# First self-attention of a decoder: sums of weights on two 64-column tiles, values behind the projection, a third buffer of weights

## What was changed

The weights get a third buffer, whose padding GpSimd zeroes as well. The matmul that sums the weights, one for each pair of batches with both heads as 128 columns of stationary data, becomes two, each with one head's 64 columns, which write partitions 0 to 63 and 64 to 127. TensorE's program has the values of g-1 behind the scores of g+1 and the projection of g-2, and VectorE makes the weights of g+1 ahead of the division of g-1.

```diff
-    a = [... for o in (33152, 29568)]
+    a = [... for o in (33152, 29568, 37240)]
...
-        nc.gpsimd.memset(a[1][:, :, :, T:TP], 0.0).then_inc(*padded.next())
-        pool.wait_ge(padded.handle, padded.at(8))
+        for i in (1, 2):
+            nc.gpsimd.memset(a[i][:, :, :, T:TP], 0.0).then_inc(*padded.next())
+        pool.wait_ge(padded.handle, padded.at(9))
...
             for j in range(J):
-                m = nc.tensor.matmul(c.ps[:, 6 + g % 2, NT + 2 * j:NT + 2 * j + 2],
-                                     a[g % 2][:, j].rearrange("p r t -> p (r t)"), half[:, :, 0], start=True, stop=True)
+                for r in range(2):
+                    m = nc.tensor.matmul(c.ps[r * TP:(r + 1) * TP, 6 + g % 2, NT + 2 * j:NT + 2 * j + 2],
+                                         a[g % 3][:, j, r], half[:, :, 0], start=True, stop=True)
             m.then_inc(*summed.next())
...
         for g in range(GH + 2):
             if g < GH:
                 sums(g)
-            if 1 <= g <= GH:
-                weigh(g - 1)
             if g + 1 < GH:
                 scores(g + 1)
             if g >= 2:
                 out(g - 2)
+            if 1 <= g <= GH:
+                weigh(g - 1)
             if g < GH:
                 spread(g)
...
         def weights(g):
             dve.wait_ge(squared.handle, squared.at(g + 1))
-            if g >= 2:
-                dve.wait_ge(weighed.handle, weighed.at(g - 1))
-            nc.vector.tensor_tensor(a[g % 2][:, :, :, 0:T],
+            if g >= 3:
+                dve.wait_ge(weighed.handle, weighed.at(g - 2))
+            nc.vector.tensor_tensor(a[g % 3][:, :, :, 0:T],
...
         for g in range(GH + 1):
             if g < GH:
                 invert(g)
+            if g + 1 < GH:
+                weights(g + 1)
             if g >= 1:
                 divide(g - 1)
-            if g + 1 < GH:
-                weights(g + 1)
```

More of the change, by code:

```diff
@@ L406, in l0_attention @@
     square = [c.at(32256 + 448 * i, NT) for i in range(2)]
-    a = [c.at(o, J * 2 * TP).rearrange("p (j r t) -> p j r t", j=J, r=2) for o in (33152, 29568)]
+    a = [c.at(o, J * 2 * TP).rearrange("p (j r t) -> p j r t", j=J, r=2) for o in (33152, 29568, 37240)]
     yT = [c.at(34048 + 1024 * i, 1024).rearrange("p (r b t) -> p r b t", r=2, b=B) for i in range(2)]
@@ L542, in _ @@
         copied(pe, NB - 1)
-        pe.wait_ge(padded.handle, padded.at(8))
+        pe.wait_ge(padded.handle, padded.at(9))
         pe.wait_ge(gate_exp.handle, gate_exp.at(4))
@@ L584, in weigh @@
                                      v[h * TP:h * TP + T, j, g * HD:(g + 1) * HD],
-                                     a[g % 2][h * TP:h * TP + T, j, :, 0:T], start=True, stop=True)
+                                     a[g % 3][h * TP:h * TP + T, j, :, 0:T], start=True, stop=True)
             m.then_inc(*weighed.next())
@@ L727, in divide @@
                     rnorm.rearrange("p r (h j t) -> p h j r t", h=2, j=J)[:, h], ALU.mult).then_inc(*y_in.next())
-        dve.wait_ge(padded.handle, padded.at(8))
+        dve.wait_ge(padded.handle, padded.at(9))
         weights(0)
```

## What the kernel has to compute

```python
k = jnp.repeat(k, R, axis=2); v = jnp.repeat(v, R, axis=2)     # R = 2
qk = jnp.einsum('bthd,bshd->bhts', q, k) * scale
a = qk ** DEG                                                  # DEG = 2
gate = logG[:, :, :, None] - logG[:, :, None, :]
a = jnp.where(causal, a * jnp.exp(gate), 0.0)
norm = jnp.sum(a, axis=-1) + 1e-06
y = jnp.einsum('bhts,bshd->bthd', a, v)
y = y / jnp.transpose(norm, (0, 2, 1))[..., None]
...
return y.reshape(B, T, H * R * D) @ Wc + bc
...
x = _layernorm(x + _L0_attn_ref(x, ...), axis=-1)
```

## Baseline

| what | value |
|---|---|
| time, median of 3 runs | 1672.33 us (1667.32 to 1672.77) |
| span of the profiled execution | 1666.3 us |
| TensorE busy (matmul) | 1627.4 us, 98% of the span |
| VectorE, ScalarE, GpSimd busy | 67%, 45%, 14% |
| chain of work that ended last, TensorE's share | 89% |
| loop of the first self-attention, sums of group 0 to the last projection | 72.9 to 136.4 us |

### Profiler output for the unedited kernel

How to read it: one execution, slowest core, us unless ns; L and a number is a source line. 1 busy time by engine, 2 the same in 40 slices (tenths; PEclk the granted TensorE clock), 3 DMA queues, 4 the chain that set the end, 5 groups by cost and what they waited for, 6 DMA issues and landing times.

```text
span 1666.3 us, 35653 instructions
## 1 busy us (share of the span) xinstructions
PE 1627.4 (98%) x15234; PEld 1104.8 (66%) x15234; DVE 1113.9 (67%) x1974; ACT 749.9 (45%) x1297; POOL 239.1 (14%) x428
## 2 busy tenths in 40 slices
PE   9999999999999899999999999999999999999998
PEld 5575367777755666655377777764566767777765
DVE  3735899999566763266899999435445289999623
ACT  2223366666413641144366666312444366666411
POOL 0011300000010313011200000010455000000030
PEclk9999999999999999999999999999999999999999
DMA  8302020000040011051020000050300220000010
GB/s 280 86 13 83 1 78 2 2 2 2 2 187 1 2 59 40 1 133 48 1 97 2 2 2 2 4 240 0 64 1 1 114 89 2 2 2 2 2 44 11
DMA packets 35522, 71.10 MB, mean 43 GB/s; under 512 B 25359, under 2 KB 29775, under 8 KB 31433
## 3 DMA queue, kind: packets, MB, share of 16 engines
q1 hardware_dynamic: 35240, 68.71, 12.6%
q10 hardware_dynamic: 126, 0.11, 0.0%
HBM read 68.36 MB, written 0.46 MB: 41 GB/s over the span
## 4 chain that ended last, share of the span: by engine, by line
PE 89%; DVE 6%; ACT 2%; POOL 1%; issue 1%; DMA 1%; SPq 0%; DVEq 0%; POOLq 0%; ACTq 0%
PE ps L1122 14%; PE ps L1135 14%; PE ps L1035 13%; PE ps L1501 9%; PE ps L361 9%; PE ps L946 3%; PE ps L2599 3%; PE ps L1150 3%; PE ps L528 2%; PE ps L1961 2%; PE ps L956 1%; POOL arena L1795 1%; PE ps L2626 1%; PE ps L982 1%; PE ps L967 1%
## 5 line engine op out<-in xcount | busy, mean ns | idle before, releaser
L1236 ACT ACTIVATE arena<-ps,softmax_stats 128x1500 f32<-128x1500 f32 x168 | 253.8, 1511 | 193.0 <-DVE softmax_stats L1317 190.8
L1135 PEld LDWEIGHTS ps<-arena,ctx_pos 125*64 125x64 f32 x4608 | 222.3, 137 | 58.4 <-issue 55.4
L1122 PE MATMUL ps<-ident,arena 64*125 64x64 f32 x4032 | 239.1, 271 | 1.9 <-ACT arena L1236 1.6
L1135 PE MATMUL ps<-arena,ctx_pos 125*64 125x128 f32 (+1 forms) x4608 | 240.5, 262 | 0.0
L1122 PEld LDWEIGHTS ps<-ident,arena 64*125 64x125 f32 x4032 | 226.8, 185 | 17.0 <-issue 13.5
L1035 PE MATMUL ps<-ctx_feat,arena 64*128 64x500 f32 x1008 | 230.5, 590 | 0.0
L1243 ACT COPY arena<-ps 125x512 f32<-125x512 f32 x336 | 172.5, 600 | 77.9 <-PE ps L1122 77.9
L1315 DVE TENSOR_REDUCE softmax_stats<-ps 128x1 f32<-128x500 f32 x252 | 170.6, 678 | 49.0 <-PE ps L1035 48.6
L361 PE MATMUL ps<-arena 128*128 128x256 f32 x736 | 174.7, 383 | 3.5 <-DVE arena L1630 1.2
L1328 DVE TENSOR_SCALAR arena<-arena,softmax_stats 128x1500 f32<-128x1500 f32 x168 | 168.3, 1002 | 5.9
L1501 PE MATMUL ps<-x_feat,arena 128*128 128x448 f32 (+1 forms) x416 | 167.9, 549 | 1.2 <-DVE arena L1613 1.2
(11 more groups left out here) (324 smaller groups left out, 1931.7 us busy)
## 6 DMA issues: line engine op xcount, KB each, us to landing
ctx_pos<-in_ctx SPq DMA_DIRECT2D x1, 2688.0 KB
arena<-in_L1f_gate SPq DMA_DIRECT2D x1, 2304.0 KB, 12.1
arena<-in_L1f_up SPq DMA_DIRECT2D x1, 2304.0 KB, 17.0
arena<-in_L1f_down SPq DMA_DIRECT2D x1, 2304.0 KB, 7.8
arena<-in_L0a_Wq SPq DMA_DIRECT2D x1, 2048.0 KB, 10.9
arena<-in_L0a_Wc SPq DMA_DIRECT2D x1, 2048.0 KB, 18.8
arena<-in_L0x_Wq SPq DMA_DIRECT2D x1, 2048.0 KB, 9.9
arena<-in_L0x_Wo SPq DMA_DIRECT2D x1, 2048.0 KB, 8.3
```

What stands on the lines that cost most here:

```text
L1122: m = nc.tensor.transpose(c.ps[0:LP, turn_bank(i, k, r), n * 64:(n + 1) * 64], probs[i % 2][e][rows, l * LP:(l + 1) * LP], c.ident[rows, r ...
L1135: m = nc.tensor.matmul(y[r * 64:(r + 1) * 64, lo:hi], c.ctx_pos[:, j, l, e, :], pT[i % 2][:, lo // 64:hi // 64, LT * e + l, :], start=(l = ...
L1236: nc.scalar.activation(probs[i % 2][e].rearrange("p (k l) -> p k l", k=3), sc[e], ACT.Exp, bias=low[:, i % 4, e:e + 1], accum_out=total[:, ...
```

## Expected

The prediction took TensorE as the loop's limit, busy 30.0 of 30.0 us, a pass being 7.58 us of work. Terms of -0.3 - 1.0 + 1.75 = +0.4 us gave no measurable change: 1672.5 us, between 1668 and 1677 us.

## On the chip

The kernel needs nearly the same time, 0.49% less.

| what | before | changed kernel |
|---|---|---|
| time, median | 1668.28 us (9 runs, 1665.77 to 1674.08) | 1662.35 us (9 runs, 1657.85 to 1663.70) |
| ratio | 1 | 0.9951, 95% interval 0.9933 to 0.9969 |
| span of the profiled execution | 1666.3 us | 1661.9 us |
| loop: first sums to first statistics of the norm | 72.88 to 135.54 = 62.66 us | 72.87 to 129.27 = 56.40 us |

The changed kernel is faster by 0.49%, 5.9 us between the medians. The stage ahead of the loop is untouched: the first sums start at the same time, within 0.01 us.

What follows compares the result with a forecast made beforehand.

Steps and rivals of the forecast that it cites:

- a sum of +0.4 us: Whole change: -0.3 us first passes, -1.0 us sums, +1.75 us loop end; no measurable change, chance 0.79 within 0.3%.
- the split sums at 0.85 us: Sums in the loop: 16 instructions take 0.85 us, 0.13 less a group, 1.0 us gained over 8 groups.
- sums at 0.5 us: Fast side: sums would gain 3.8 us in place of 1.0, about 1670 us; faster by over 0.3%, chance 0.11.
- the new order takes none of TensorE's work away: Loop: values behind the projection or a third buffer leave the 7.58 us of work a pass, only fill gaps.
- 0.3 us in the first passes: Start of the loop: new order or third buffer fills gaps, some 0.3 us gained.
- 0.4 and 1.35 us of waiting for the division: Loop's end: last projection waits about 1.35 us, the one before about 0.4 us; 1.75 us lost.
- a danger from the new waits at the end: Loop's end: idle time halves the clock, last projection takes 3.65 us more; 1677.5 us with slower norm; slower, chance 0.10.

## Review

### Why the prediction was wrong

The forecast was no change: 1672.5 us against 1672.3 us of before, from a sum of +0.4 us. The kernel became 5.9 us faster (0.49%), at 1662.35 us. The other 4 us between the forecast and the measured time are its starting point: the kernel before had a median of 1672.3 us in the three runs that the forecast started from, 1668.3 us in nine, and 1666.5 us in 52 later ones.

**The main cause.** The sums over the keys got cheaper. They stream only two columns, so what they cost is nearly all the loading of their weights. Split over two column halves that alternate, they take 0.56 us a group in place of 0.98, though there are 16 instructions in place of 8. Over 8 groups that is 3.4 of the 5.9 us, and it is the whole of the loop's gain: at full clock the loop takes 59.75 us in the kernel before, 56.41 us with the sums alone split, and 56.40 us with the whole change. With the order and the third buffer alone it took 60.24 us, and the time did not move (ratio 1.0012, 0.9994 to 1.0031). The 59.75 us are those of a kernel before with filler matmuls, 59.85 us less 0.1 us for the fillers.

**The term that was mis-sized.** The prediction put the split sums at 0.85 us, since the scores, also 16 instructions with 64 columns of weights on alternating halves, took 0.92 us. But those stream 112 columns, and the estimate left nearly all of that time in. The same form of weights with two columns took 0.56 us. So the gain of the term was 3.4 us and not 1.0. The prediction named sums at 0.5 us as its way to the fast side, which was nearer; but even so it came only to about 1670 us, 2.3 us under its starting point, less than half of what was measured.

**The two ways in which a half-wide load is cheaper.** With the two halves used one after the other, four pairs each, the sums took 0.82 us; in alternation 0.56 us. So narrower loads alone give 0.16 of the 0.42 us, and the alternation the other 0.26. The median weight load of the sums takes 192 ns at 128 columns and 138 ns at 64 in the traces, 54 ns less. The Trainium skill ("TensorE: Matmul & The Clock Gate", LDWEIGHTS) has the load go by the number of columns, P / 1.2 ns; 64 columns fewer would be an estimated 53 ns by it, and the trace agrees. The same page (Part 3, The mechanism) says that a weight load overlaps running matmuls only where the row group differs. Here all 128 rows are in use in every one of these instructions, and still alternating column halves runs at 35 ns an instruction against 51 ns, so the trace does not agree, and the measurement decides: between different column halves part of the loading is hidden as well. Whether it is hidden behind the other half's load or behind its matmul, no run here separates.

**The step that was left out.** The prediction held that the new order takes none of TensorE's work away. It does: behind the values, which work on half of the rows, the spread, which does too, takes 0.77 us and not 0.95. Behind split sums the scores, both on half of the columns, take 0.82 us and not 0.92; behind whole sums they stayed at 0.92 us. That is 0.28 us a pass. The reverse shows at the end of the loop: before, the last values stood directly behind a spread and took 0.88 us, and in the changed kernel, behind a projection, they take 1.10 us. The Trainium skill ("TensorEngine Tiling (Array Packing)", Key Properties) says that a change of the tiling mode (into how many parts the array is cut by rows and columns) drains TensorE. The traces agree in direction: the pass of the kernel before changes its mode five times (sums whole, values on row halves, scores on column halves, projection whole, spread on row halves), that of the changed kernel three times.

**The steps that were right.** The prediction gave the new order 0.3 us in the first passes. With the sums alone split, in the old order, TensorE waits 0.35 us for the weights ahead of the third sums; in the changed kernel this wait is gone. The last values now stand between the last two projections, and the prediction gave 0.4 and 1.35 us of waiting for the division, 1.75 us in all. The trace has 0.49 and 1.26 us, 1.75 us in all. These waits also cancel what the order wins, as the loop at 56.40 us is no shorter than with the sums alone split. With only the last values put back ahead of the last projection but one, the loop fell to 54.87 us; the time, 1660.2 us, does not tell it from the 1660.6 us of the changed kernel over 21 runs.

**The rest is the clock, and its cause is open.** Of the loop's 62.66 us in the profiled execution of before, 2.9 us came from the clock at its lower level (1.2 GHz) from 76 to 83 us. That belongs to that execution: none of the seven other traces has the lower level in the loop, and at full clock the loop is 59.75 us. Over all runs the mean granted clock was 0.9932 before (52 runs) and 0.9950 with the change (21 runs). Among the runs of one and the same kernel 0.001 of mean clock goes with 1.4 us, so this is an estimated 2.5 us, give or take 1.5 by the scatter of the runs. With 3.35 us of loop it makes 5.9 us, the measured difference. The other way round, the mean times of the two kernels brought to the same clock are 3.9 us apart, near the loop's 3.35 us. The prediction looked at the clock only as a danger from the new waits at the end; the granted clock there was 1.00 (120 to 134 us). Whether the change raises the clock, and how, is not settled: filling TensorE's gaps ahead of the loop and in its first pass with matmuls that nobody reads, the one explanation that was tried, did nothing (mean clock 0.9924, 1667.4 us).

### What to carry to other kernels

Where a matmul streams only a few columns its cost can be mostly the weight load, and splitting the stationary side into column halves that alternate can beat fewer, wider instructions (here 16 in 0.56 us against 8 in 0.98 us); take the size from what the array does with few columns, not from a row that streams over a hundred. Put instructions that use the array in the same halves next to each other, and look at the last pass of the pipeline by itself: the same order that wins 0.28 us a pass lost 1.75 us at the end. Read the granted clock of every run before a difference below half a per cent is given to the code.

### What the runs showed of the hardware that was not expected

The mean granted clock went with the form of the sums in every kernel that was run:

| sums | kernel | mean clock | runs | median us |
|---|---|---|---|---|
| whole | before | 0.9932 | 52 | 1666.5 |
| whole | order and buffer alone | 0.9932 | 12 | 1668.6 |
| whole | before, gaps filled | 0.9924 | 12 | 1667.4 |
| split | whole change | 0.9950 | 21 | 1660.6 |
| split | last values ahead | 0.9943 | 10 | 1660.2 |
| split | halves one after the other | 0.9954 | 10 | 1662.1 |
| split | sums alone split | 0.9984 | 5 | 1657.1 |

The loop is under 4% of the program, and the places where the clock stood at its lower level lay in other stages in all traces but that of before. They change from one profiled execution to the next, though some come back: near 1080 us in five of the eight traces, near 1140 us and near 836 us in four each. The traces do not show why, and five runs are few for the highest mean. The order of the medians fits the clock: the loop of the kernel with the sums alone split is 1.5 us longer than that with the last values ahead (56.41 against 54.87 us), and its median is 3.1 us lower, at the higher clock.

TensorE had more idle time at the start of the loop in the changed kernel (busy 1.32 of 2 us from 73 to 75 us, 1.85 before) and kept the full clock through 77 to 79 us, where the trace of before had half. In these two traces idle time just ahead of the place did not tell whether the clock fell there.
